# Attention 0 with scores in two row tiles, two masked key copies, and one group of probability copies on VectorE

## What was changed

The queries keep high and low parts of four heads, now as two halves of 64 rows with two heads each (32 rows of high, 32 of low parts). The keys stand in two masked copies instead of four, and each half of the rows is multiplied by them in a row tile of its own. The order of heads, and with it the rows into which `wo` is loaded (eight transfers instead of one), follows. The low parts of the queries are written in pieces of 32 rows. VectorE copies the third group in every step. In steps with a third group, half of `scores0` now stands ahead of the third group's transposes and half behind them.

```diff
-        kb2 = [sb(f"kb{i}", [P, QH, B], F32R) for i in "hl"]
+        kb2 = [sb(f"kb{i}", [P, KB, B], F32R) for i in "hl"]          # KB = 2
...
-            sp.dma_start(wo_raw[:], wo.rearrange("(c p) n -> p c n", p=P)).then_inc(wo_in, 16)
+            for j in range(QH):
+                for e in range(2):
+                    rows = slice(32 * j + DH0 * e, 32 * j + DH0 * e + DH0)
+                    head = chunk_head(e, j)
+                    sp.dma_start(wo_raw[rows, :, :], wo.rearrange("(c h d) n -> h d c n", c=KC, d=DH0)[head]).then_inc(wo_in, 16)
...
             def k_high(b):
                 act.wait_ge(k_ps, b + 1)
-                for j in range(QH):
+                for j in range(KB):
...
-                    if lagging and c % 2 == 0:
-                        act.wait_ge(pt_ps, 3 * g - 6 + 3)
-                        nc.scalar.activation(pt_k0[:, c % 2, :, 0, :],
-                                             ps_t[:, c % 2, :].rearrange("p (j n) -> p j n", j=QH), ACT.Copy).then_inc(pt_act, 1)
...
             def q_low(b, k):
+                dve.wait_ge(q_hi, 4 * b + 2 * k + 2)
                 for e in range(2):
-                    dve.wait_ge(q_hi, 4 * b + 2 * k + e + 1)
-                    rows, other = slice(64 * e, 64 * e + 64), slice(64 - 64 * e, 128 - 64 * e)
-                    pick = q_rows(rows, k)
-                    nc.vector.tensor_tensor(pick(other), q_bank(k)[rows, :].rearrange("p (c n) -> p c n", c=2),
-                                            pick(rows).bitcast(F32), ALU.subtract).then_inc(q_lo, 1)
+                    for h in range(2):
+                        rows, other = (slice(64 * h + 32 * i, 64 * h + 32 * i + 32) for i in (e, 1 - e))
+                        nc.vector.tensor_tensor(q_part(other, k, e), q_bank(k)[rows, :].rearrange("p (c n) -> p c n", c=2),
+                                                q_part(rows, k, e).bitcast(F32), ALU.subtract).then_inc(q_lo, 1)
             def k_low(b):
-                dve.wait_ge(kb_hi, QH * (b + 1))
-                for j in range(QH):
+                dve.wait_ge(kb_hi, KB * (b + 1))
+                for j in range(KB):
...
-                    if c < NC0 + 2 and (before or c >= 2) and c % 2 == 1:
+                    if c < NC0 + 2 and (before or c >= 2):
                         dve.wait_ge(pt_ps, 3 * g - 6 + 3)
                         nc.vector.tensor_copy(pt_k0[:, c % 2, :, 0, :],
...
+            def half_rows(h):
+                return slice(64 * h, 64 * h + 64)
             def scores1(g, c):
-                for j2 in range(2):
-                    if not (isinstance(g, int) and g == 0):
-                        pe.wait_ge(max1, QH * g - 2 + 2 * j2)
-                    nc.tensor.matmul(ps_s1[:, j2, :], q2[:, c, P:2 * P], kb2[0][:, 2 * j2:2 * j2 + 2, :],
-                                     start=True, stop=False)
-                    last = nc.tensor.matmul(ps_s1[:, j2, :], q2[:, c, P:2 * P], kb2[1][:, 2 * j2:2 * j2 + 2, :],
-                                            start=False, stop=True)
+                for i in range(2):
+                    for h in range(2):
+                        if i == 0 and not (isinstance(g, int) and g == 0):
+                            pe.wait_ge(max1, QH * g - 2 + 2 * h)
+                        last = nc.tensor.matmul(ps_s1[:, h, :], q2[half_rows(h), c, P:2 * P], kb2[i][half_rows(h), :, :],
+                                                start=i == 0, stop=i == 1)
                 last.then_inc(s1_ps, 1)
-            def scores0(g, c):
-                if not (isinstance(g, int) and g == 0):
+            def scores0(g, c, h, last_part):
+                if last_part:
+                    pe.wait_ge(s0_part, g + 1)
+                elif not (isinstance(g, int) and g == 0):
                     pe.wait_ge(max0, QH * g)
-                nc.tensor.matmul(ps_s0[:], q2[:, c, 0:P], kb2[0][:, :, 0:P], start=True, stop=False)
-                nc.tensor.matmul(ps_s0[:], q2[:, c, 0:P], kb2[1][:, :, 0:P], start=False, stop=True).then_inc(s0_ps, 1)
+                for i in range(2):
+                    last = nc.tensor.matmul(ps_s0[:, B * h:B * h + B], q2[half_rows(h), c, 0:P],
+                                            kb2[i][half_rows(h), :, 0:P], start=i == 0, stop=i == 1)
+                last.then_inc(s0_ps if last_part else s0_part, 1)
...
-                    if c + 1 < NC0:
+                    if c + 1 < NC0 and not lagging:
+                        scores0(g + 1, c + 1, 0, False)
                         scores1(g + 1, c + 1)
-                    if lagging:
+                        scores0(g + 1, c + 1, 1, True)
+                    elif c + 1 < NC0:
+                        scores1(g + 1, c + 1)
+                        scores0(g + 1, c + 1, 1, False)
                         transposed(tb, tc, 2)
-                    if c + 1 < NC0:
-                        scores0(g + 1, c + 1)
+                        scores0(g + 1, c + 1, 0, True)
+                    elif lagging:
+                        transposed(tb, tc, 2)
```

More of the change, by code:

```diff
@@ L283, in product3 @@
     return nc.tensor.matmul(out, a[1], b[0], start=False, stop=last, skip_group_check=True)
+KB = 2
 def chunk_head(c, j):
-    return 2 * QH * (c // 2) + 2 * j + c % 2
+    return 2 * QH * (c // 2) + QH * (c % 2) + 2 * (j % 2) + j // 2
 def attention0(nc, sh, hidden, wq, wkv, wo, ffn, ln_w, latent, dec_w, dec_b):
@@ L311, in attention0 @@
         bias = sb("bias", [P, H0, B])
-        own_rows = sb("own_rows", [P, QH])
+        own_parts, own_sums = sb("own_parts", [P, 4, KB]), sb("own_sums", [P, 2, KB])
+        own_rows = sb("own_rows", [P, KB])
         xs = sb("xs", [P, 2, D])
@@ L344, in attention0 @@
         vt_ps, vt_sb = sem("vt_ps"), sem("vt_sb")
-        s1_ps, s0_ps = sem("s1_ps"), sem("s0_ps")
+        s1_ps, s0_ps, s0_part = sem("s1_ps"), sem("s0_ps"), sem("s0_part")
         max1, max0 = sem("max1"), sem("max0")
@@ L365, in act_copies @@
         def act_copies(b, c):
-            return 5 * KC * b + 5 * (c // 2) + 3 * (c % 2)
+            return 2 * (NC0 * b + c)
         def dve_copies(b, c):
-            return KC * b + c // 2
+            return NC0 * b + c
         def q_bank(k):
@@ L381, in v_bank, with q_part @@
             return ps_y[:, 0 if isinstance(b, int) and b == 0 else 1, 0:B]
-        def q_rows(rows, k):
-            return lambda r: q2[r, :, :].rearrange("p (c e) n -> p c e n", e=2)[:, 2 * k:2 * k + 2, rows.start // 64, :]
+        def q_part(rows, k, e):
+            return q2[rows, :, :].rearrange("p (c e) n -> p c e n", e=2)[:, 2 * k:2 * k + 2, e, :]
         @block.sync
@@ L417, in _ @@
             own.link(nc.gpsimd.memset(sh.mhalf[:], -0.5))
[L418 to L424, removed]
+            own.link(nc.gpsimd.memset(own_parts[:], SCALE0))
+            own.link(nc.gpsimd.affine_select(out=own_parts[:], in_=own_parts[:], compare_op=ALU.is_ge, fill=0.0, base=0,
+                                             pattern=[[-2 * DH0, 4], [-DH0, KB]], channel_multiplier=1))
+            own.link(nc.gpsimd.affine_select(out=own_parts[:], in_=own_parts[:], compare_op=ALU.is_ge, fill=0.0,
+                                             base=DH0 - 1, pattern=[[2 * DH0, 4], [DH0, KB]], channel_multiplier=-1))
+            own.link(nc.gpsimd.tensor_tensor(own_sums[:], own_parts[:, 0:2, :], own_parts[:, 2:4, :], ALU.add))
+            own.link(nc.gpsimd.tensor_tensor(own_rows[:], own_sums[:, 0, :], own_sums[:, 1, :], ALU.add))
             own.link(nc.gpsimd.iota(distance_i[:], pattern=[[1, B]], base=-P, channel_multiplier=-1))
@@ L474, in wo_high @@
             def wo_high(kcs):
-                act.wait_ge(wo_in, 16)
+                act.wait_ge(wo_in, 8 * 16)
                 for kc in kcs:
@@ L481, in q_high @@
                 for e in range(2):
-                    rows = slice(64 * e, 64 * e + 64)
-                    nc.scalar.activation(q_rows(rows, k)(rows), q_bank(k)[rows, :].rearrange("p (c n) -> p c n", c=2),
+                    nc.scalar.activation(q_part(slice(0, P), k, e), q_bank(k).rearrange("p (c n) -> p c n", c=2),
                                          ACT.Copy).then_inc(q_hi, 1)
@@ L726, in k_transposed @@
                 if not (isinstance(b, int) and b == 0):
-                    pe.wait_ge(q_lo, 4 * b + 2)
+                    pe.wait_ge(q_lo, 8 * b + 4)
                 for kc in range(KC):
@@ L737, in values @@
                 if isinstance(b, int) and b == 0:
-                    pe.wait_ge(q_lo, 2)
+                    pe.wait_ge(q_lo, 4)
                 else:
-                    pe.wait_ge(q_lo, 4 * b + 4)
+                    pe.wait_ge(q_lo, 8 * b + 8)
                 for kc in range(KC):
@@ L748, in values_back @@
                 if isinstance(b, int) and b == 0:
-                    pe.wait_ge(q_lo, 4)
+                    pe.wait_ge(q_lo, 8)
                 for t in range(2):
@@ L752, in values_back @@
                 last.then_inc(v_ps, 1)
+            def half_rows(h):
```

(38 more changed lines are left out.)

## The computation

```python
# x: (4, 256, 512)
q = (x @ Wq).reshape(4, 256, 32, 16)
k, v = (x @ Wkv)[..., :16], (x @ Wkv)[..., 16:]
scores = jnp.einsum('bqhd,bkd->bhqk', q, k) * 16 ** -0.5
scores = jnp.where(causal, scores + slopes * (pos_k - pos_q), -jnp.inf)
attn = jax.nn.softmax(scores, axis=-1)
out = jnp.einsum('bhqk,bkd->bqhd', attn, v).reshape(4, 256, 512) @ Wo
x = layernorm(x + out)
```

## The kernel as it stood

| | before |
|---|---|
| median of three runs | 900.6 us (898.39 to 901.23) |
| profiled execution | 898.68 us, span 897.0 us |
| TensorE busy over the span | 848.6 us (95%) |
| VectorE busy | 678.7 us (76%) |
| ScalarE busy | 449.6 us (50%) |
| GpSimd busy | 385.7 us (43%) |
| mean granted TensorE clock | 0.986 |

### Profiler output for the unedited kernel

One profiled execution on the slowest core, in us unless ns is written; L12 is line 12 of the kernel. 1 busy time (PEld: TensorE's weight loads), 2 busy tenths in 40 slices (PEclk: granted clock), 3 DMA queues, 4 the chain that ended last, 5 costly groups with the idle time before them and its releaser, 6 DMA issues. The chain is left out here.

```text
span 897.0 us, 14102 instructions
## 1 busy us (share of the span) xinstructions
PE 848.6 (95%) x4856; PEld 701.1 (78%) x4856; DVE 678.7 (76%) x1379; ACT 449.6 (50%) x1113; POOL 385.7 (43%) x278
## 2 busy tenths in 40 slices
PE   8789999997999999999988999999999999999987
PEld 7477777765888888888877888888887877888765
DVE  6976767785754556654379888888899999999876
ACT  6789899986433335333454333333443433343414
POOL 1555454552210000000325666665574766676634
PEclk9899999999999999999999999999999999999999
DMA  8000000000233324332313333222223333232002
GB/s 298 24 25 1 26 0 0 1 1 24 72 105 105 105 73 138 123 98 94 104 61 118 118 118 114 85 106 106 79 98 117 118 118 118 89 117 83 8 1 94
DMA packets 20148, 73.64 MB, mean 82 GB/s; under 512 B 3841, under 2 KB 4353, under 8 KB 16129
## 3 DMA queue, kind: packets, MB, share of 16 engines
q1 hardware_dynamic: 20096, 72.99, 23.5%
HBM read 70.88 MB, written 2.10 MB: 81 GB/s over the span
## 5 line engine op out<-in xcount | busy, mean ns | idle before, releaser
L445 POOL TENSOR_TENSOR a_p<-a_p,a_rinv 128x512 f32<-128x512 f32 (+1 forms) x63 | 91.9, 1480 | 103.0 <-DVE a_rinv L635 103.0
L177 POOL TENSOR_TENSOR a_wq0l<-a_q_raw,a_wq0h 128x768 fp32r<-128x768 f32 x32 | 62.8, 1977 | 145.5 <-ACT a_wq0h L149 145.5
L497 ACT ACTIVATE a_p<-a_sc,a_nmax 128x256 f32<-128x256 f32 (+1 forms) x256 | 112.9, 451 | 5.5 <-DVE a_nmax L608 5.3
L1106 DVE SCALAR_TENSOR_TENSOR f_gated<-f_th,banks 128x512 f32<-128x512 f32 x28 | 19.2, 687 | 91.2 <-ACT f_th L1016 91.2
L177 POOL TENSOR_TENSOR a_wq1l<-a_q_raw,a_wq1h 128x768 fp32r<-128x768 f32 x32 | 63.2, 1990 | 56.9 <-ACT a_wq1h L149 56.9
L608 DVE CUSTOM_DVE_ANT_0 a_sc<-a_ps_s,a_bias 128x256 f32<-128x256 f32 (+1 forms) x256 | 74.4, 348 | 7.9 <-PE a_ps_s L761 7.3
L1016 ACT ACTIVATE f_th<-banks 128x512 f32<-128x512 f32 x28 | 16.7, 598 | 111.3 <-PE banks L283 111.3
L1578 DVE TENSOR_TENSOR early<-banks,early 128x1536 f32<-128x1536 f32 (+2 forms) x48 | 58.6, 1220 | 15.8 <-PE banks L283 14.1
L972 POOL TENSOR_TENSOR f_ln_rstd<-f_ln_ve,mhalf 128x2 f32<-128x2 f32 x4 | 2.8, 696 | 143.2 <-DVE f_ln_ve L215 143.2
L1585 DVE TENSOR_REDUCE a_sc<-early 128x12 f32<-128x1536 f32 (+2 forms) x48 | 58.2, 1212 | 0.6
L799 PE MATMUL a_ps_t<-ident,a_p 128*128 128x128 f32 x384 | 54.9, 279 | 2.3 <-ACT a_pt_k L519 1.9
(11 more groups left out here) (320 smaller groups left out, 2791.8 us busy)
## 6 DMA issues: line engine op xcount, KB each, us to landing
a_q_raw<-wqkv SPq DMA_DIRECT2D x15, 1536.0 KB, 6.4
a_p_raw<-wproj SPq DMA_DIRECT2D x16, 1024.0 KB, 4.8
gu_raw<-ffn SPq DMA_DIRECT2D x28, 512.0 KB, 4.0
early<-ffn SPq DMA_DIRECT2D x28, 256.0 KB, 2.6
x<-hidden SPq DMA_DIRECT2D x1, 2048.0 KB, 13.3
out<-x SPq DMA_DIRECT2D x8, 256.0 KB, 2.0
a_xs<-hidden SPq DMA_DIRECT2D x3, 512.0 KB, 3.5
a_q_raw<-wqkv SPq DMA_DIRECT2D x4, 384.0 KB, 3.5
```

What stands on the lines that cost most here:

```text
L177: self.nc.gpsimd.tensor_tensor(self.wq2[e][1][:, kc, :], self.q_raw[:, kc, :], self.wq2[e][0][:, kc, :].bitcast(F32), ALU.subtract).then_i ...
L445: nc.gpsimd.tensor_tensor(p[:, c % 2, :, :], p[:, c % 2, :, :], spread(rinv[:, c % 2, t, :], 2, p.shape[-1]), ALU.mult).then_inc(done, 1)
L497: last = nc.scalar.activation(p[:, c % 2, j, :], s[:, c % 2, j, :], ACT.Exp, scale=-1.0, bias=nmax[:, c % 2, j:j + 1], accum_out=rsum[:, c ...
```

## Expected

No single engine sets attention 0's end, but nearly full TensorE and ScalarE and the waits between them. Against 12 to 15 us returned, 8 to 10 us of VectorE's added 18 reach the end: about 4.5 us faster, 896 us, range 886 to 906.

## Timing with the edit

New time over old: 1.040, so slower.

The changed kernel takes 938.6 us (median, 930.33 to 941.05) against 900.91 us for the kernel before: 1.040 times as long, 95% interval 1.0328 to 1.0472. The whole loss lies in attention 0, which now fills about 262 us instead of 218.

The account below looks back on a forecast made before the run.

Parts of the forecast that it names:

- VectorE's new work: Attention 0: 16 more copies 11.0 us, query remainder pieces 11.0 us more, key remainders 3.8 us less; 18 us more.
- the relief of ScalarE: Attention 0: ScalarE loses 16 third-group copies and half its key copies, about 13.2 us; with vanished waits, 12 to 15 us returned.
- vanished waits: Attention 0: output products no longer wait on ScalarE's third-group copies, 4.1 us in 120 us.
- that balance: Attention 0: 8 to 10 us of VectorE's added work reaches the end against 12 to 15 us returned; about 4.5 us faster.
- full at the batch edges: Batch edges of attention 0: VectorE already full and late there, so most added work reaching the end lands there, 8 to 10 us.
- The strongest way to the other side: Even steps: VectorE's copies wait for transposes behind short scores' maxima, as in odd ones (8.9 us); about 906 us; slower 0.28.
- that gain: TensorE's score products, attention 0: work halved only if row tiles run side by side; bound two of four 403 ns products.

## Afterwards

### Why the prediction was wrong

The forecast was 896 us (886 to 906), faster by 4.5 us; the kernel takes 938.6 us, 38 us slower.

**The main cause** is VectorE at the batch edges: there its instructions run one after another, and what the change put on it stands ahead of the maxima for which TensorE's next scores wait. The largest single part is the query remainders (the low parts of the queries), in 32 pieces instead of 16: with half of them left out of the changed kernel it took 921.4 us, 17 of the 38 us back and clear of the noise. At one edge the pieces took 2.84 us, the next maxima began 5.4 us after the last of the step before, and TensorE stood idle for 1.65 us. With half of the pieces that gap was 0.20 us.

**What failed.** The prediction priced VectorE's new work rightly (copies 691 ns against 690 forecast, pieces 687 against 689, 18 us more in all) and then assumed that only 8 to 10 us of it would reach the end, while the relief of ScalarE and vanished waits returned 12 to 15 us. Both halves of that balance failed. Sixteen of the pieces cost more in the changed kernel than their own 11 us, namely 17; put alone on the kernel before they cost 6.3 us (906.6 us), so the rest is their company. The prediction called VectorE full at the batch edges, which its row over 40 us cannot show; a shorter window of the kernel before does, with 2.97 us busy of the 3 us from 109 us, and it is there that the work was added. And no run shows that ScalarE's relief returned anything to the end: over the 40 us from 140 us it is busy for 31.31 us instead of 37.26, waiting for others. The output products' wait for ScalarE's copies did go, but in the same 120 us TensorE's weight loads now wait 6.4 us for VectorE's maxima instead of 1.3.

**The waits behind the new order.** The strongest way to the other side had been named rightly as VectorE waiting for transposes that now stand behind the short scores' maxima, but at 906 us. The wait was there, 24.7 us instead of 8.9 in 120 us, but by itself it does not set the time: with half of the pieces left out it was still 24.5 us, in a kernel 17 us faster. Putting the transposes back gave 929.2 us, 9.4 us less than the changed kernel, with the wait still 19.7 us and intervals that overlap. What is clear of the noise is order and start together: with half of the pieces left out, the old order and one transfer of the output weights gave another 11.0 us (921.4 to 910.4 us). That is the second part.

**The start.** The eight transfers of the output weights were seen in the diff and given no price. They delayed the weights from 11.8 to 17.5 us on ScalarE; one transfer alone gave 935.7 us, 2.9 us less and within the noise. Pieces, order and transfers undone together gave 910.4 us, 28.2 of 38 us.

**The row tiles and the copies.** Side by side, the four later score products of a step start in pairs (four in 0.73 us from 141.94 us), as the kernel was to gain from; the prediction left that gain open between nothing and half. But with the row tiles, the two key copies and the short scores in two parts, all of VectorE's extra work taken away again, order and transfer as before and the copies of even steps back on ScalarE, the kernel took 906.6 us, 6.3 us more than before. No gain reaches the end there. That is no price of the row tiles either: with the transposes in the old place the second part of the short scores waits for the first on TensorE, 6.9 us over attention 0, a wait that the changed kernel does not have. Whether it makes the 6.3 us was not tried. The copies on VectorE are worth about 3.8 us (910.4 against 906.6 us), with intervals that overlap. The Trainium skill, "TensorEngine Tiling (Array Packing)", section "PSUM Bottleneck", says that tiling speeds up TensorE but not the emptying of PSUM, and advises to use both ScalarE and VectorE for it. The run with the copies shared again, 3.8 us faster, points the same way without being clear of the noise.

**The clock** was not in the prediction at all. TensorE fell to 1.2 GHz after gaps: behind the one of 1.65 us it was granted 0.50 from 150 to 156 us, and attention 0 holds an estimated 59 us at that level instead of 7. With products that nobody reads in the gaps, every wait kept, the time at 1.2 GHz fell to about 24 us and the kernel took 932.2 us, 6.4 us less, with intervals that overlap; what the clock alone is worth is not shown. It is hardly the whole of what the pieces cost: the kernel with half of them left out holds about as much time at 1.2 GHz, some 30 us by the same estimate, and took 921.4 us, 10.8 us less than the one with the filled gaps, with intervals that do not meet.

The Trainium skill, "TensorE: Matmul & The Clock Gate", section "HAM oscillation — how this bites in real kernels", reckons the loss as half of the time at the lower clock, which for 35 us fewer (59 to 24) would be 18 us, an estimate by that page. The medians differ by 6.4 us and the two profiled executions by 4.9 us (941.05 and 936.2), so the measured return is less here; the products in the gaps took time of TensorE themselves, and how much of the difference that explains is open.

What stays open: how the 11 us by which the pieces cost more in company divide between waits and clock, and what makes up the 6.3 us that stay with the row tiles.

### What to carry to other kernels

Before moving work to a less busy engine, list its instructions at the stage edges in their order and see what stands ahead of the result that others wait for: here 11 us of such work cost 17. A piece of 32 rows cost VectorE what one of 64 did (687 and 689 ns), so a layout that halves the rows of a piece doubles the bill. Size filler products to the gap: too many of them, partly in the wrong place, gave 945.8 us and fitted ones 932.2 us, which is a gain over 938.6 us that is not clear of the noise. No run shows a return from the relief of ScalarE, 93% busy before, as what feeds it came later.

### What the runs showed of the hardware that was not expected

A gap of 1.65 us on TensorE was followed by some 6 us at a granted clock of 0.50. The executions of one kernel, the one with fitted products in its gaps, spread with the clock: 928 us at a mean clock of 0.983 and 0.984, 936 and 939 us at 0.975 and 0.976. The 64x512 row-tile products started two at a time (two in 0.50 us at 141.94 us and two more from 142.28 us; the four took 0.73 us, against 1.17 us for four full-height ones from 117.65 us in the kernel before). At 64x256 the two parts of the short scores, on either side of transposes, have no partner, and their first products took 388 ns in the mean.

Eight transfers of 128 KB each into 16 partitions landed in 8.0 us each (median), and ScalarE got the 1 MB of weights 5.3 us later than with one transfer (17.49 against 12.19 us). From 8 to 15 us the queues then moved 137 to 164 GB/s, and with one transfer 352 to 416 GB/s.
